# Audio tower: the output bias of the routed experts, added by VectorE from a broadcast tile instead of by a TensorE product

## What was changed

The product with the tile of ones is gone, as is TensorE's register load of the expert's number. The bias rows of all four experts (768 values) are loaded to all 128 partitions by a DMA that reads the row 128 times, instead of into one partition of a tile that GpSimd cleared. VectorE reads the expert's number into a register, and adds the 192 values of that expert's bias while it takes the sums out of PSUM, where it copied them before.

```diff
--- before.py
+++ after.py
@@ -1063,18 +1063,16 @@
         mm.then_inc(S["hidden_done"], 1)
 
     def pe_down(pe, i):
-        e = pe.value_load(T["expert"][0:1, i:i + 1], min_val=0, max_val=N_EXPERT - 1)
         pe.wait_ge(S["hidden"], 2 * (i + 1))
         if i == 0:
             pe.wait_ge(S["h_ready"], END + len(TAIL))
-            pe.wait_ge(S["b2_loaded"], 16)
         if i >= 2:
             pe.wait_ge(S["routed_done"], i - 1)
         o = pO[i % 2][:, 0:D]
         for c in range(HC):
-            pe.matmul(o, G[:, i % 2, c * P:(c + 1) * P], w2[:, i % FFN_RING, c * D:(c + 1) * D],
-                      start=(c == 0), stop=False)
-        pe.matmul(o, T["one"][:, :], b2[:, bass.ds(e * D, D)], start=False, stop=True).then_inc(S["routed_out"], 1)
+            mm = pe.matmul(o, G[:, i % 2, c * P:(c + 1) * P], w2[:, i % FFN_RING, c * D:(c + 1) * D],
+                           start=(c == 0), stop=(c == HC - 1))
+        mm.then_inc(S["routed_out"], 1)
 
     def pe_piece(pe, k, lo, hi):
         i, n = lo + k // PIECES, k % PIECES
@@ -1121,11 +1119,16 @@
         dve.tensor_copy(eA[:, i % 2, :], pX[:, 0:P])
         dve.tensor_copy(eB[HIGH, i % 2, :], pX[HIGH, P:2 * P]).then_inc(S["rows_copied"], 1)
 
-    def dve_copy_out(dve, i):
+    def dve_add_out(dve, i):
+        if i in (0, EARLY):
+            dve.wait_ge(S["list_ready"], 1 if i == 0 else 2)
+            dve.wait_ge(S["b2_loaded"], 16)
+        e = dve.value_load(T["expert"][0:1, i:i + 1], min_val=0, max_val=N_EXPERT - 1)
         dve.wait_ge(S["routed_out"], i + 1)
         if i >= OUT_RING:
             dve.wait_ge(S[f"routed_stored{i % OUT_RING}"], 16 * (i // OUT_RING))
-        dve.tensor_copy(rout[:, i % OUT_RING, :], pO[i % 2][:, 0:D]).then_inc(S["routed_done"], 1)
+        dve.tensor_tensor(rout[:, i % OUT_RING, :], pO[i % 2][:, 0:D], b2[:, bass.ds(e * D, D)], ALU.add)\
+            .then_inc(S["routed_done"], 1)
 
     def dve_piece(dve, k, lo, hi):
         i, n = lo + k // PIECES, k % PIECES
@@ -1137,9 +1140,9 @@
             if i + 1 < hi:
                 dve_copy_rows(dve, i + 1)
             if i > lo:
-                dve_copy_out(dve, i - 1)
+                dve_add_out(dve, i - 1)
             if i + 1 == hi:
-                dve_copy_out(dve, i)
+                dve_add_out(dve, i)
 
     def sp_weights(sp, i, parts):
         slot = i % FFN_RING
@@ -1186,8 +1189,7 @@
         for i in range(FFN_RING):
             sp_weights(sp, i, (0,))
         sp.wait_ge(S["loop_over"], 1)
-        sp.wait_ge(S["b2_zero"], 1)
-        sp.dma_start(b2[0:1, :], io["b2"]).then_inc(S["b2_loaded"], 16)
+        sp.dma_start(b2[:, :], bass.AP(io["b2"].tensor, 0, [[0, P], [1, N_EXPERT * D]])).then_inc(S["b2_loaded"], 16)
         sp.wait_ge(S["scattered"], 16 * TPB * EARLY_BATCHES)
         for i in range(FFN_RING):
             sp_rows(sp, i)
@@ -1254,7 +1256,6 @@
         pool.wait_ge(S["patch_turned"], 2 * CHUNKS)
         pool.wait_ge(S["patch_copied"], 2 * CHUNKS)
         pool.wait_ge(S["patch_ready"], CHUNKS)
-        pool.memset(b2[:, :], 0.0).then_inc(S["b2_zero"], 1)
         pool.memset(eB[:, :, :], 0.0).then_inc(S["zero_ready"], 1)
         pool.memset(eA[:, :, :], 0.0).then_inc(S["zero_ready"], 1)
         pool.nop().then_inc(S["loop_over"], 1)
```

More of the change, by code:

```diff
@@ L2310, in program @@
                        "ssm_blink v_ready v_turned vT_ready scores_ready one_ready h_zero cleared mask_ready ranks_ready "
-                       "row_ready list_ready scattered scattered_late zero_ready loop_over b2_zero b2_loaded rows_turned rows_copied hidden hidden_done "
+                       "row_ready list_ready scattered scattered_late zero_ready loop_over b2_loaded rows_turned rows_copied hidden hidden_done "
                        "routed_out routed_done routed_stored0 routed_stored1 routed_stored2 ffn_loaded0 ffn_loaded1 ffn_loaded2 "
```

## The computation

```python
scores = jnp.einsum('bnc,ce->bne', x, gate_w) + gate_b
p_experts = jax.nn.softmax(scores - gate_center, axis=-1)
expert = jnp.argmax(p_experts, axis=-1).reshape(-1)
xt = x.reshape(-1, c)                                   # 8 x 375 tokens, c = 192
h = jax.nn.gelu(jnp.einsum('tc,ech->eth', xt, w1) + b1[:, None, :], approximate=False)   # hidden 768
out_all = jnp.einsum('eth,ehc->etc', h, w2) + b2[:, None, :]
out = jnp.take_along_axis(out_all, expert[None, :, None], axis=0)[0]
```

## The kernel as it stood

| | |
|---|---|
| time, median of 3 runs | 2412.24 us (2410.5 to 2412.98) |
| the profiled execution | 2409.08 us |
| its span on the core | 2407.2 us |
| mean granted TensorE clock | 0.963 of full speed |
| TensorE busy | 2186.4 us (91%) |
| VectorE busy | 1359.7 us (56%) |
| ScalarE busy | 1141.2 us (47%) |
| GpSimd busy | 861.3 us (36%) |
| DMA, mean | 63 GB/s |

### One profiled run, no edit

One profiled execution on the slowest core, in us unless ns is written; L12 is line 12 of the kernel. 1 busy time (PEld: TensorE's weight loads), 2 busy tenths in 40 slices (PEclk: granted clock), 3 DMA queues, 4 the chain that ended last, 5 costly groups with the idle time before them and its releaser, 6 DMA issues. The chain is left out here.

```text
span 2407.2 us, 45725 instructions
## 1 busy us (share of the span) xinstructions
PE 2186.4 (91%) x16643; PEld 2013.0 (84%) x16643; DVE 1359.7 (56%) x3616; ACT 1141.2 (47%) x2203; POOL 861.3 (36%) x760
## 2 busy tenths in 40 slices
PE   2999999999999999999999995978697899969988
PEld 1999999999999999999999884978465567759988
DVE  4676667667667667667667652422486365542222
ACT  1655565555555565565555541322243465542320
POOL 4444555555555555554554531101330000000000
PEclk9999999999999999999999996999799899989989
DMA  5700000000000000000000202656000010109966
GB/s 159 238 4 4 5 4 4 6 8 4 8 6 4 8 6 4 8 6 4 9 4 1 65 1 73 186 162 181 20 20 1 26 52 39 52 39 326 332 202 223
DMA packets 101336, 150.65 MB, mean 63 GB/s; under 512 B 14692, under 2 KB 79118, under 8 KB 100364
## 3 DMA queue, kind: packets, MB, share of 16 engines
q1 hardware_dynamic: 77580, 118.36, 15.6%
q10 hardware_dynamic: 17984, 20.30, 2.6%
q0 software_dynamic: 5568, 9.27, 1.3%
HBM read 102.32 MB, written 45.50 MB: 61 GB/s over the span
## 5 line engine op out<-in xcount | busy, mean ns | idle before, releaser
L290 PE MATMUL banks<-t_wt,t_l 128*128 128x128 f32 x8508 | 1045.5, 277 | 4.1 <-ACT t_l L367 2.9
L290 PEld LDWEIGHTS banks<-t_wt,t_l 128*128 128x128 f32 x8508 | 1014.9, 193 | 19.5 <-ACT t_l L367 4.1
L466 POOL TENSOR_TENSOR t_rstd<-t_var,t_minus_half 128x4 f32<-128x4 f32 (+1 forms) x379 | 367.0, 968 | 640.1 <-DVE t_var L395 638.7
L349 ACT ACTIVATE t_sq<-banks 128x512 f32<-128x512 f32 (+1 forms) x379 | 216.0, 570 | 523.2 <-PE banks L290 521.3
L403 DVE TENSOR_TENSOR t_yn<-banks,t_rstd 128x512 f32<-128x512 f32 (+1 forms) x379 | 249.1, 657 | 366.2 <-POOL t_rstd L466 364.4
L383 ACT ACTIVATE t_l<-banks,t_cols 128x512 f32<-128x512 f32 x376 | 286.6, 777 | 79.4 <-PE banks L339 76.6
L472 POOL TENSOR_TENSOR t_zrstd<-t_zvar,t_minus_half 128x8 f32<-128x8 f32 x188 | 307.6, 1637 | 25.4 <-DVE t_zvar L430 25.4
L392 DVE TENSOR_REDUCE t_ss<-t_sq 128x4 f32<-128x512 f32 (+1 forms) x379 | 244.7, 646 | 88.8 <-ACT t_sq L349 83.3
L367 ACT ACTIVATE t_l<-banks,t_cols 128x512 f32<-128x512 f32 (+1 forms) x381 | 284.8, 748 | 12.6 <-PE banks L299 7.8
L299 PE MATMUL banks<-t_ident,t_yn 128*128 128x128 f32 x1426 | 220.1, 274 | 13.1 <-DVE t_yn L403 11.9
L299 PEld LDWEIGHTS banks<-t_ident,t_yn 128*128 128x128 f32 x1426 | 173.4, 142 | 27.2 <-DVE t_yn L403 14.9
(11 more groups left out here) (324 smaller groups left out, 3305.5 us busy)
## 6 DMA issues: line engine op xcount, KB each, us to landing
t_w<-in_w SPq DMA_DIRECT2D x64, 480.0 KB
t_w<-in_w SPq DMA_DIRECT2D x27, 576.0 KB, 5.7
ect<-t_ECT SPq DMA_DIRECT2D x16, 750.0 KB, 3.2
t_l<-in_w1a SPq DMA_DIRECT2D x27, 384.0 KB, 5.3
sorted_by_expert<-t_h SPq DMA_DIRECT2D x4, 2400.0 KB, 11.0
routed_by_expert<-t_h SPq DMA_DIRECT2D x4, 2400.0 KB, 17.4
t_ectb<-ect ACTq DMA_DIRECT2D x5, 1500.0 KB, 7.9
t_w1x<-in_w1x SPq DMA_DIRECT2D x64, 97.5 KB
```

The costliest lines, as they stand in the source:

```text
L290: mm = pe.matmul(psY[bank][:, t * C:(t + 1) * C], src[:, at:at + P], T["wt"][:, 3 * (layer - 1) + k, :], start=(k == 0), stop=(k == 2))
L349: act.activation(T["sq"][:, par, 0:n], psY[bank][:, 0:n], ACT.Square).then_inc(S["squared"], 1)
L466: pool.tensor_tensor(T["rstd"][:, par, 0:n], T["var"][:, par, 0:n], T["minus_half"][:, 0:n], ALU.pow)\
```

## A guess before measuring

TensorE was taken to set the pace for most expert tiles; 4 us from early tiles plus 2.9 us from late ones made 6.9 us less, giving 2405.5 us, between 2402 and 2410.5 us.

## On the chip

Change in run time: -0.37%.

Over 12 runs of each the changed kernel took 2400.99 us (median; 2396.97 to 2406.74) and the kernel before 2410.9 us (2405.92 to 2414.48). The ratio is 0.9963 (95% interval 0.9952 to 0.9974), some 8.9 us less. In a second comparison it was 0.9969 (0.9958 to 0.9981), some 7.5 us less. So the change makes the kernel faster by about a third of a per cent, and the time falls just under the range that was given.

What follows compares the result with a forecast made beforehand.

Steps and rivals of the forecast that it cites:

- A product costs 0.33 us on TensorE: In the expert tiles, TensorE sets the pace for most; the bias product with no gap behind it is worth 0.33 us a tile.
- 14 tiles ahead of the first stop give 4.6 us, of which 4 were counted: Tiles before the stop ending at 1600.18 us: 14 x 0.33 = 4.6 us gain, 4 counted because the token chain delays TensorE.
- The stop behind the early tiles keeps its length: Stop ending at 1600.18 us follows the last early tile: SyncE's queue stores it before fetching late tiles' weights and rows.
- The four tiles ahead of the stop for rows give nothing: Late tiles before the stop at 1635.15 us: no gain, since the awaited rows come from a busy DMA queue.
- The nine tiles behind it give 2.9 us, and the stop that is VectorE's moves along: Late tiles after the 1635.15 us stop: 9 x 0.33 = 2.9 us gain; VectorE's stop at 1652.79 us moves along.
- VectorE's register load and addition cost nothing: Per tile on VectorE: load about 0.8 us, hidden in 2.1 us average idle; addition about the copy's 358 ns; nothing counted.
- The wide bias load is harmless: Bias load ahead of the tiles: the wider load goes out long before it is used; no cost counted.
- the stage's sum: Over the 27 expert tiles, between about 1508 and 1684 us: 4 + 2.9 = 6.9 us less.
- the early term: The fourteen tiles before the stop ending at 1600.18 us: 4 us gain counted.
- the late one: The late thirteen tiles: nothing from the first four, 2.9 us gain from the nine after the 1635.15 us stop.

## Looking back

### Why the prediction was too cautious

The main cause of the gain is that 27 bias products of 0.33 us each left TensorE, which sets the pace where the tiles run. With product and register load taken away and nothing put in their place the kernel took 2399.07 us against 2410.02 us, a ratio of 0.9953 (0.9936 to 0.9970). The whole change gave 0.9963 (0.9952 to 0.9974) in one comparison and 0.9969 (0.9958 to 0.9981) in another, 8.9 and 7.5 us less. With the product alone taken away and the register load kept, the 27 tiles took 178.2 us in the trace, against 186.6 us in the kernel before. The kernel before and the changed one were each profiled twice.

**A product costs 0.33 us on TensorE: right.** A tile with no stop in it takes 5.17 us with the product and 4.85 us without.

**14 tiles ahead of the first stop give 4.6 us, of which 4 were counted: too small, and this is the step that failed.** At full clock the changed kernel takes 5.2 us less from the second tile to the last early sums (85.0 against 90.2 us). The products give 4.3 us of it, a little under 14 x 0.33 since a stop of 1.93 us, where TensorE waits for VectorE, becomes 2.25 us. The rest is a term that the sum put at nothing without a reason: TensorE's own register load. With that load alone taken away the same stretch is 1.4 us shorter, and with the product alone taken away it is 1.4 us longer than with neither; VectorE's part takes 0.3 to 0.5 us back. The load costs where TensorE has just waited for another engine: there the down product starts 0.72, 0.51 and 0.52 us behind the row transpose in three tiles with the load, and 0.22 us behind it in nearly all other tiles and without the load. In the second profile of the kernel before the load's last step ends 0.06 to 0.17 us ahead of the down product in these three tiles, and over 0.8 us ahead of it in most others. The profile put the gap down to ScalarE's GELU, and the kernel without the load shows that this is wrong: its product starts before that GELU ends.

The Trainium skill's "Advanced Engine Details and Errata", section "Sequencer Loop", says that engine instructions are pushed into a queue, while control instructions are executed by the sequencer itself. That agrees with these rows as far as the load passes unseen where products are queued and shows where the queue has just run empty. The same section of the Trainium skill's "Advanced Engine Details and Errata" also says that other engine instructions can be read and queued while the sequencer executes. No overlap of that kind shows here: in the kernel that kept the load and used its value nowhere, the product of the first such tile still started 0.16 us after the load's last step.

**The stop behind the early tiles keeps its length, since the store of the last early tile precedes the late tiles' fetches: right.** It is 9.1 us from the last early sums to the next transpose in the second profiles of both kernels.

**The four tiles ahead of the stop for rows give nothing: not settled.** In the second profiles they and the stop take 34.63 us before and 34.58 us in the changed kernel, so 1.3 us of products left and the stop took their place (4.11 us before, 5.24 us after). In the first profiles they take 34.97 and 32.45 us, with a stop of 4.27 and of 2.95 us.

**The nine tiles behind it give 2.9 us, and the stop that is VectorE's moves along: nearly, in one of two profiles.** In the second profiles the last stretch fell from 47.46 to 45.11 us, 2.35 us less; the stop that is VectorE's became longer (2.35 to 2.78 us), and part of a tile behind it ran at half clock. In the changed kernel's first profile the last stretch took 47.40 us, as before, and that stop grew to 4.40 us: ahead of it VectorE waited 3.11 us for the store of an earlier tile. So that stop depends on the stores too. The four tiles and the last stretch together took 82.4 and 82.1 us before and 79.9 and 79.7 us in the changed kernel, 2.4 to 2.6 us less where 2.9 us were forecast for both; how it falls to the two parts changes with the execution.

**VectorE's register load and addition cost nothing: right but for 0.3 to 0.5 us.** With VectorE's part alone added the ratio was 1.0002 (0.9990 to 1.0014). The load takes 0.6 us of its queue in most tiles and 0.9 us in the first; the 0.8 us forecast were read from TensorE's first load, where most take 0.6 us. It stands in time in which VectorE waits. The addition takes 358 ns, as the copy did, but starts 0.11 us later behind the product, and three early tiles are 0.1 us longer each. The Trainium skill's "VectorE: DVE Perf Modes", section on the TRN2 errata, has (N+151)/0.96 ns for an fp32 addition, which gives 357 ns for 192 columns (an estimate by that page), and the trace agrees.

**The wide bias load is harmless: right.** The kernel that kept the narrow load and the clearing gained no less than the changed one.

So the stage gives 5.24 + 0.05 + 2.35 = 7.64 us in the second profiles at full clock in the early stretch, where 6.9 us were forecast; both lie in the two measured intervals. Part of the closeness is luck: the early term was too small and the late one too large.

**The range was too narrow, and its base was off.** The three runs at hand lay between 2410.5 and 2412.98 us and gave 2412.24 us as a base; later medians of the same kernel were 2410.9 us (12 runs) and 2410.02 us (23 runs, between 2402.53 and 2416.1 us). Of the 4.5 us by which the forecast of 2405.5 us was too high, 1.3 us are the base, 0.7 us the stage's sum, and 0.2 us the rounding of the forecast. The other 2.3 us are the gap between 7.6 us in the traces and 9.9 us between these two medians; the measured interval (6.3 to 11.6 us less) holds 7.6 us, and whether there is more, and where, stays open. With the base alone put right, and the range with it, the measured time would lie inside. Single runs scatter by several microseconds, and that has at least one visible source: the first tile's transpose comes at 1491.2, at 1494.2 to 1494.5 or at 1495.5 to 1495.9 us, depending on where TensorE ran at half clock ahead of it, and the changed kernel shows two of these three. What sets the group in an execution was not tried.

### What to carry to other kernels

Where an engine sets the pace, count what its own queue does as well as its instructions: here a register load behind a wait was exposed, though the same load cost nothing in a stream of products. A small addend fitted well into the instruction that takes sums out of PSUM, since the addition of 128x192 took what the copy took, 358 ns. When a change is worth some microseconds, compare traces stretch by stretch and look at the granted clock first, for two executions of one kernel can be several microseconds apart before the changed code is reached.

### What was not expected of the hardware

TensorE's register load costs nothing in most tiles but up to 0.50 us in a single tile (0.72 against 0.22 us from transpose to product) where TensorE had just waited, 1.4 us over the 14 early tiles. The same load and the addition on VectorE cost 0.3 to 0.5 us over them.

The granted clock gives an unchanged program several timelines. Around 1460 to 1480 us it was 0.73 in one profile of the changed kernel and 0.59 in the other, and the same pairs of instructions (128x192) took 0.49 us in the first and 0.84 to 0.85 us in the second; it was 0.59, with 0.85 us, in both profiles of the kernel before. The Trainium skill's "TensorE: Matmul & The Clock Gate", section "What's actually happening", says that the number of slow products at the start of the same kernel varies from run to run. These traces show the like in the middle of a kernel; its start was not looked at.
